# Graph network on one Trainium2 core: the gate network of the sorting stage taken eight tiles at a time, and spread over both rankings

### What is the reference?

```python
# layer 0 (normalised graph convolution)
out_deg = segment_sum(ones, src); in_deg = segment_sum(ones, dst)
msg = features[src] * rsqrt(max(out_deg, 1))[src][:, None]
agg = segment_sum(msg, dst) * rsqrt(max(in_deg, 1))[:, None]
...
# layer 1 (filtered convolution)
gate = silu(edge_attr @ W1.T + b1) @ W2.T + b2          # 40 -> 48 -> 48, per edge
ei = emb[atom_z[src]]; ej = emb[atom_z[dst]]
gate = gate + sum(ei * (ej @ adaptW.T), axis=-1, keepdims=True)
cw = where(distances < CUTOFF, 0.5 * (cos(pi * distances / CUTOFF) + 1), 0)
mj = node_mult[dst]
msg = gate * h[dst] * (cw * mj)[:, None]
agg = segment_sum(msg, src)
...
x = layernorm(x + layer(x))                              # after each of four layers
```

### What does the change do?

A gate step now takes the eight tiles of a unit. The attributes of two groups of four tiles lie one above the other on 80 partitions, the first weights stand twice on the diagonal of an 80x96 matrix, the second weights twice on that of a 97x96 matrix. A step is one product of 512 columns and four products of 96 columns. Eight steps lie ahead of the first counts, six ahead of the first ranking, one after each third unit of it, three ahead of the second ranking, one after each third unit of that, and what is left behind it. The row of ones is set by GpSimd and no longer by a DMA. In the degree work TensorE issues the element products of the four tiles before (`types(k - 1)`) ahead of the degree products of the new four, and the one-hot rows of 128 columns are compared with a float16 line. The attributes are laid out for this on the host.

```diff
--- before.py
+++ after.py
@@ -180,16 +180,17 @@
 def load_constants(nc, keep, d):
 
     c = {}
-    spec = dict(ident=[P, P], before=[P, P], ones=[P, P], spare=[P, 1], w0=[2 * (D + 1), 2 * D], f1=[NA, D],
-                f1b=[D, 1], f2=[D + 1, D], 
+    spec = dict(ident=[P, P], before=[P, P], ones=[P, P], spare=[P, 1], w0=[2 * (D + 1), 2 * D], f1=[2 * NA, 2 * D],
+                f1b=[2 * D, 1], f2=[2 * D + 1, 2 * D], 
                 gamma1=[P, D], beta1=[P, D], rb2=[P, D],
                 w3=[2 * (D + 1), 2 * D], gamma3=[P, D], beta3=[P, D], zline=[P, NZ],
-                rline=[P, NR], mean=[P, D], scale3=[P, D], upper=[P, P], lane=[P, P],
+                rline=[P, NR], mean=[P, D], scale3=[P, D], upper=[P, HI], lane=[P, P],
                 hline=[P, HI], lline=[P, LO], jcol=[P, 4])
     for name, shape in spec.items():
         c[name] = keep.sb(name, shape)
     c["wline"] = keep.sb("wline", [P, NW], F16)
     c["identb"] = keep.sb("identb", [P, P], BF16)
+    c["lane16"] = keep.sb("lane16", [P, P], F16)
     for name in ("r1a", "r1b", "r1c", "r2a", "r2b", "r2c"):
         c[name] = keep.sb(name, [KS, NR * D], BF16)
     for name in ("pairs_a", "pairs_b", "pairs_c"):
...
@@ -206,21 +207,26 @@
         placed, split, emptied = s.sem("placed"), s.sem("split"), s.sem("emptied")
         pt = s.ps([P, 512])
         block = ctx.enter_context(nc.Block())
-        loads = [("f1", d["f1"]), ("f1b", d["f1b"].unsqueeze(1)),
-                 ("embT", d["embT"]), ("adT", d["adT"]),
+        loads = [("embT", d["embT"]), ("adT", d["adT"]),
                  ("gamma1", d["gamma1"].partition_broadcast(P)), ("beta1", d["beta1"].partition_broadcast(P)),
                  ("rb2", d["rb2"].partition_broadcast(P)), ("gamma3", d["gamma3"].partition_broadcast(P)),
                  ("beta3", d["beta3"].partition_broadcast(P))]
 
-        N_LOADS = len(loads) + 10 + 5 * NR
+        N_LOADS = len(loads) + 8 + 8 + 5 * NR
 
         @block.sync
         def _(sp):
             for name, src in loads:
                 sp.dma_start(c[name][:, :], src).then_inc(landed, 16)
 
-            sp.wait_ge(emptied, 2)
-            for name, block in (("f2", 0), ("w0", 0), ("w0", 1), ("w3", 0), ("w3", 1)):
+            sp.wait_ge(emptied, 4)
+            for i in range(2):
+                cols = slice(i * D, (i + 1) * D)
+                sp.dma_start(c["f1"][i * NA:(i + 1) * NA, cols], d["f1"]).then_inc(landed, 16)
+                sp.dma_start(c["f1b"][cols, :], d["f1b"].unsqueeze(1)).then_inc(landed, 16)
+                sp.dma_start(c["f2"][cols, cols], d["f2"]).then_inc(landed, 16)
+                sp.dma_start(c["f2"][2 * D:2 * D + 1, cols], d["f2b"].unsqueeze(0)).then_inc(landed, 16)
+            for name, block in (("w0", 0), ("w0", 1), ("w3", 0), ("w3", 1)):
                 top, cols = block * (D + 1), slice(block * D, (block + 1) * D)
                 sp.dma_start(c[name][top:top + D, cols], d[name]).then_inc(landed, 16)
                 sp.dma_start(c[name][top + D:top + D + 1, cols], d[name + "b"].unsqueeze(0)).then_inc(landed, 16)
...
@@ -412,9 +422,9 @@
         row = [s.sb(f"row{r}", [P, NT], I32) for r in range(2)]
         zw = s.sb("zw", [P, NW], BF16)
         early = s.sb("early", [P, 8 * FOUR * NW // 4 + FOUR * P])
-        attr = [early[0:NA, k * FOUR * P:(k + 1) * FOUR * P] for k in range(2)]
-        hidden = [early[0:D + 1, (2 + k) * FOUR * P:(3 + k) * FOUR * P] for k in range(2)]
-        gate = [early[:, 4 * FOUR * P + k * FOUR * D:4 * FOUR * P + (k + 1) * FOUR * D] for k in range(2)]
+        attr = [early[0:2 * NA, k * FOUR * P:(k + 1) * FOUR * P] for k in range(2)]
+        hidden = [early[0:2 * D + 1, (2 + k) * FOUR * P:(3 + k) * FOUR * P] for k in range(2)]
+        gate = [early[:, 4 * FOUR * P + k * STEP * D:4 * FOUR * P + (k + 1) * STEP * D] for k in range(2)]
         half = early[:, :].bitcast(BF16)
         woh = [half[:, k * FOUR * NW:(k + 1) * FOUR * NW].rearrange("p (i w) -> p i w", i=FOUR) for k in range(3)]
         poh = [half[:, 3 * FOUR * NW + k * FOUR * P:3 * FOUR * NW + (k + 1) * FOUR * P].rearrange(
...
@@ -456,8 +466,9 @@
         U, K, B = len(units), len(fours), len(banks)
         halves = {k: ragged(n, FOUR) for k, (_, n) in enumerate(units)}
         half_at = [sum(len(halves[i]) for i in range(k)) for k in range(U + 1)]
-        first, second = 10, 20
-        third = first + second + U
+        first, second, every = 8, 6, 3
+        third = first + second + U // every
+        fourth = third + 3
 
         def landed(sems, k):
 
...
@@ -467,14 +478,10 @@
         def _(sp):
             sp.dma_start(dst[:, :], d["dst_pad"].rearrange("(p t) -> p t", p=P)).then_inc(dst_loaded, 16)
             sp.dma_start(src[:, :], d["src_pad"].rearrange("(p t) -> p t", p=P)).then_inc(src_loaded, 16)
-            for b in range(2):
-                sp.dma_start(hidden[b][D:D + 1, :].rearrange("p (t e) -> p t e", t=FOUR),
-                             along(c["ones"][0:1, :], FOUR)).then_inc(ones_placed, 16)
-
             def attr_load(k):
-                t0, n = fours[k]
                 wait(sp, hidden_mult, k - 1)
-                sp.dma_start(attr[k % 2][:, 0:n * P], d["attr"][:, t0 * P:(t0 + n) * P]).then_inc(attr_loaded[k % 2], 16)
+                sp.dma_start(attr[k % 2][:, :], d["attr"][:, k * FOUR * P:(k + 1) * FOUR * P]).then_inc(
+                    attr_loaded[k % 2], 16)
 
             attr_load(0)
             attr_load(1)
...
@@ -482,12 +489,12 @@
             sp.dma_start(norm[:, :], d["norm"].rearrange("(p t) -> p t", p=P)).then_inc(pay_loaded, 16)
             sp.dma_start(near[:, :], d["dist"].rearrange("(p t) -> p t", p=P)).then_inc(dist_loaded, 16)
             sp.dma_start(z[:, :], d["z"].rearrange("(p w) -> p w", p=P)).then_inc(z_loaded, 16)
-            for k in range(K):
-                t0, n = fours[k]
+            for k in range(U):
+                t0, n = units[k]
                 sp.wait_ge(gate_copied, k + 1)
                 sp.dma_start(d["gate"].rearrange("(p t) c -> p (t c)", p=P)[:, t0 * D:(t0 + n) * D],
                              gate[k % 2][:, 0:n * D]).then_inc(gate_stored[k % 2], 16)
-                if k + 2 < K:
+                if k + 2 < U:
                     attr_load(k + 2)
             for r in range(2):
                 sp.wait_ge(based, r + 1)
...
@@ -662,7 +671,7 @@
                 wait(dve, p_turned, k - 1)
                 wait(dve, degreed, k - 2)
                 for i in range(n):
-                    v.tensor_scalar(poh[k % 2][:, i, :], c["lane"][:, :], st_["p"][:, t0 + i:t0 + i + 1], None,
+                    v.tensor_scalar(poh[k % 2][:, i, :], c["lane16"][:, :], st_["p"][:, t0 + i:t0 + i + 1], None,
                                     ALU.is_equal)
                     last = v.tensor_scalar(woh[k % 3][:, i, :], c["wline"][:, :], st_["w"][:, t0 + i:t0 + i + 1],
                                            None, ALU.is_equal)
...
@@ -678,7 +687,7 @@
                                            accum_out=extra[:, t0 + i, 3:4]).then_inc(z_picked, 1)
 
             for b in range(2):
-                dve.wait_ge(gate_stored[b], 16 * len(range(b, K, 2)))
+                dve.wait_ge(gate_stored[b], 16 * len(range(b, U, 2)))
             dve.wait_ge(ab_ready, 2)
             for k in range(K):
                 hots(k)
...
@@ -703,22 +712,20 @@
         @block.tensor
         def _(pe):
             t = nc.tensor
-            pe.wait_ge(ones_placed, 32)
+            pe.wait_ge(ones_placed, 2)
 
             def gates(k):
 
-                if k < K:
-                    _, n = fours[k]
+                if k < U:
                     pe.wait_ge(attr_loaded[k % 2], 16 * (k // 2 + 1))
                     wait(pe, silued, k)
-                    t.matmul(ps[0:D, 6, 0:n * P], c["f1"][:, :], attr[k % 2][:, 0:n * P], start=True,
+                    t.matmul(ps[0:2 * D, 6, 0:FOUR * P], c["f1"][:, :], attr[k % 2][:, :], start=True,
                              stop=True).then_inc(hidden_mult, 1)
                 if k:
-                    _, n = fours[k - 1]
                     pe.wait_ge(silued, k)
                     wait(pe, gate_copied, k - 1)
-                    for i in range(n):
-                        last = t.matmul(ps[:, 7, i * D:(i + 1) * D], hidden[(k - 1) % 2][:, i * P:(i + 1) * P],
+                    for i in range(FOUR):
+                        last = t.matmul(ps[:, 7, i * 2 * D:(i + 1) * 2 * D], hidden[(k - 1) % 2][:, i * P:(i + 1) * P],
                                         c["f2"][:, :], start=True, stop=True)
                     last.then_inc(gate_mult, 1)
 
...
@@ -769,8 +776,8 @@
                     if k + 1 < U:
                         turn(r, k + 1)
                     look(r, k)
-                    if at is not None:
-                        gates(at + k)
+                    if k % every == every - 1 and at + k // every <= U:
+                        gates(at + k // every)
 
             for k in range(first):
```

(58 more changed lines are left out.)

### What does the profiler show before the change?

The page is one execution under the profiler, slowest core; times in us unless marked ns, Lnnn a source line. Parts: engine busy times, 40 slices in busy tenths (PEclk is TensorE's granted clock), DMA queues, the critical chain, the costliest instruction groups (busy, mean ns, idle before and its releaser), DMA issues. The chain is left out here.

```text
span 5656.9 us, 61270 instructions
## 1 busy us (share of the span) xinstructions
PE 3195.0 (56%) x18269; PEld 2526.8 (45%) x18269; DVE 3447.8 (61%) x8948; ACT 1093.4 (19%) x2473; POOL 2702.8 (48%) x2440
## 2 busy tenths in 40 slices
PE   4688585554266655355554426666666664666710
PEld 2355362222056654355554424444444654666710
DVE  4333676666444437767779966666666784444389
ACT  2123231111000002100015543333333010000211
POOL 0047877666477752477740027772000007776224
PEclk9999997656555555565555558888888555555555
DMA  1011011111411142122212211110000231111203
GB/s 29 26 29 29 24 18 25 35 35 33 153 18 19 19 20 88 62 40 39 39 31 48 50 40 20 20 20 6 1 1 1 90 113 21 19 19 18 69 25 111
DMA packets 296017, 212.83 MB, mean 38 GB/s; under 512 B 213670, under 2 KB 264824, under 8 KB 295712
## 3 DMA queue, kind: packets, MB, share of 16 engines
q1 hardware_dynamic: 151872, 90.45, 6.7%
q0 software_dynamic: 75072, 50.40, 5.7%
q10 hardware_dynamic: 68768, 68.25, 3.6%
HBM read 129.37 MB, written 79.43 MB: 37 GB/s over the span
## 5 line engine op out<-in xcount | busy, mean ns | idle before, releaser
L1061 POOL DMA_INDIRECT last_rows<-tmp_table,keep_take x391 | 426.0, 1089 | 934.2 <-SPq L1153 815.3
L1061 POOL DMA_INDIRECT l_rows<-tmp_table,keep_take x391 | 388.8, 994 | 564.9 <-POOLq L172 446.1
L519 POOL DMA_INDIRECT tmp_sorted<-sort_pay,sort_row x391 | 439.5, 1124 | 419.5 <-DVE sort_row L620 300.6
L1061 POOL DMA_INDIRECT gcn_rows<-tmp_table,keep_take x391 | 429.0, 1097 | 174.8 <-issue 118.9
L1061 POOL DMA_INDIRECT l_rows<-tmp_table,l_take x391 | 430.5, 1101 | 149.4 <-issue 118.8
L531 POOL DMA_INDIRECT tmp_sorted<-sort_cnt,sort_row x391 | 383.3, 980 | 189.9 <-issue 113.7
L598 DVE SCALAR_TENSOR_TENSOR sort_run<-psum,keep_before 128x128 f32<-128x128 f32 x782 | 172.5, 286 | 350.5 <-PE psum L761 350.5
L1419 PE MATMUL psum<-keep_identb,rel_parts 128*105 128x128 bf16 x1564 | 144.0, 245 | 399.2 <-issue 331.4
L1082 DVE TENSOR_TENSOR l_acc<-l_acc,psum 128x49 f32 (+2 forms) x1222 | 268.1, 219 | 164.8 <-PE psum L1125 8.9
L1344 DVE TENSOR_REDUCE rel_best<-psum 128x96 f32<-128x768 f32 x196 | 184.9, 956 | 238.6 <-PE psum L1429 238.6
L676 DVE SCALAR_TENSOR_TENSOR sort_run<-psum,sort_early 128x392 f32<-128x392 f32 x391 | 197.9, 562 | 217.0 <-PE psum L811 217.0
(11 more groups left out here) (328 smaller groups left out, 8936.9 us busy)
## 6 DMA issues: line engine op xcount, KB each, us to landing
flt_gate<-tmp_sorted SPq DMA_DIRECT2D x48, 208.0 KB, 2.4
tmp_table<-n_row ACTq DMA_DIRECT2D x14, 700.0 KB, 3.3
n_x<-tmp_table SPq DMA_DIRECT2D x28, 350.0 KB, 3.3
tmp_table<-sort_hot ACTq DMA_DIRECT2D x14, 686.0 KB, 4.2
sort_hot<-in_x ACTq DMA_DIRECT2D x14, 672.0 KB, 6.6
n_x<-in_x SPq DMA_DIRECT2D x14, 672.0 KB, 4.7
tmp_table<-l_acc ACTq DMA_DIRECT2D x28, 336.0 KB, 5.1
n_x<-tmp_table SPq DMA_DIRECT2D x28, 336.0 KB, 3.0
```

The costliest lines, as they stand in the source:

```text
L519: nc.gpsimd.indirect_dma_start(out=d["sorted"], in_=pay[:, t, :], in_offset=None, out_offset=bass.IndirectOffsetOnAxis(ap=row[0][:, t:t + ...
L1061: self.nc.gpsimd.indirect_dma_start(out=self.msgs[:, j * self.S:(j + 1) * self.S], out_offset=None, in_=table, in_offset=bass.IndirectOffs ...
```

### How fast was the old version?

| what | value |
|---|---|
| time, median of 3 executions | 5656.55 us (5655.66 to 5666.09) |
| profiled execution | 5658.85 us, span 5656.9 us |
| busy share of the span | PE 56%, PE weight loads 45%, DVE 61%, ACT 19%, POOL 48% |
| first ranking | 254.6 to about 574 us |
| second ranking | about 750 to 868 us |
| granted TensorE clock, 50 us stretches from 0 to 850 us | 1.00 of full speed |
| granted TensorE clock, 850 to 900 us; 950 to 1000 us; 1450 to 1500 us | 0.84; 0.64; 0.53 |

### Faster or slower?

The edit saved 4.0% of the run time.

The changed kernel takes 5429.12 us (median; 5427.08 to 5434.48), against 5656.1 us of the kernel before: a ratio of 0.9598, 95% interval 0.9582 to 0.9615, so 227 us less. The profiled span fell from 5656.9 to 5428.0 us, by 228.9. Of these, 225.0 us lie in the sorting stage: the next stage's first load is issued at 1298.0 us instead of 1523.0. What follows took 4133.9 us and takes 4130.0, a difference that means nothing: in the runs of the experiments it takes 4126.8 to 4135.3.

A forecast was written before the change was run, and what follows sets the result against it. The prediction took the sorting stage to be bound by a chain that hands over several times, from the first key's counts to GpSimd's scatters. Savings of 123 + 70 + 40 = 233 us gave 5424 us, range 5395 to 5480.

The forecast's parts named there:

- an earlier start of GpSimd's first scatter: Head of the sorting stage: GpSimd's first scatters start near 218 instead of 341.9 us, 123 us earlier.
- a second scatter without waits: GpSimd's second scatter loses its 76.2 us of waits, keeps some 7 for contention: 70 us saved.
- the scaled node rows hidden under the last scatters: Sorting stage's end: most of the 50 us tail (1473 to 1523) hides under the last scatters, 40 us saved.
- two steps fewer lie ahead of them: Ahead of the first key's counts: two gate steps fewer give 9 us.
- The first ranking's pace: First ranking: 3.7 us a unit, so 13 units take 48 us before GpSimd's scatters start.
- The gate step in every third of them: First ranking: a gate step of about 4.3 us on TensorE falls on every third unit.
- The steps ahead of the ranking: Ahead of the first ranking: six bigger gate steps of about 7.6 us fit under the scan.
- The slack behind the first scatter: Second ranking, with gates, ends near 630 us, well before 776, when the first scatter ends: slack of 150 us.
- contention with VectorE: GpSimd's second scatter: some 7 us of the 76.2 us of waits are kept for contention.
- The other side: GpSimd's descriptors slowed by VectorE's fast operations and TensorE's early clock fall lose all 233 us: about 5670; given little chance.

### Why was the prediction right, and what it mis-sized?

**Forecast and outcome.** The forecast was 5424 us (range 5395 to 5480) as the sum of three savings: 123 us from an earlier start of GpSimd's first scatter, 70 us from a second scatter without waits, 40 us from the scaled node rows hidden under the last scatters. The kernel takes 5429.12 us. The three terms measured 123.4 (341.9 to 218.5 us), 60.0 (second scatter 571.0 to 511.0 us) and 41 (from the last scatter's start to the next stage's load 51.4 us before, 10.0 after). That is 225 us in the sorting stage. The other 4 us lie outside it, where runs differ by as much.

**The main cause.** GpSimd's two scatters of 391 tiles, run back to back, are the stage's critical path once the ranking lets them begin, so the time falls as they start earlier and wait less. The start moves the end nearly one for one: with a gate step after every unit of the first ranking instead of every third, the first scatter started 42.9 us later, the next stage loaded 38.3 us later and the kernel took 43.3 us more, with the same number of steps and the same TensorE work. The earlier start has two large parts. Six steps of some 7 us under the scan of the counts, instead of 20 of 6.66 us that outlasted it, close the gap of 77 us (177.5 to 254.6 us) between the counts and the ranking. A step after each third unit instead of each one brings 13 units from 87 to 48 us. The remaining 7 us are the counts, ready at 170.2 us and not at 177.5, as two steps fewer lie ahead of them (9 us were forecast).

**The first ranking's pace** was right: 3.7 us a unit of eight tiles were forecast and (218.5 - 170.2)/13 = 3.7 measured. The gate step in every third of them was a little too large in the forecast (4.3 us on TensorE; 3.67 from the start of its first product to the end of its last). The steps ahead of the ranking were too large too (7.6 against 7.05 us), with no effect, since they fit under the scan either way. With a step after every unit the start moved by more than the steps' products: 8 more steps of 3.67 us make 29 us, and the other 13 are waits of some 1.2 us in each step for the load of its attributes, which the changed kernel's steps, one in three units, do not have.

**The slack behind the first scatter** was right, and larger: the second ranking was to end near 630 us and ended at 600, 177 us before GpSimd takes its result. So where the remaining gate steps stand is free: with all of them moved out of the second ranking the kernel took 5429.96 us.

**The second scatter** was the mis-sized term, 60 us and not 70. The 76.2 us of waits did all go, and the prediction allowed 7 us for contention with VectorE. GpSimd's scatters of this part were busy 393.1 us against 383.3 before, 9.8 us more. Another 5.2 us the prediction did not count: the 0.30 us between two issues had passed inside the waits, and now stand by themselves (118.9 us instead of 113.7). The timeline of the kernel after shows where the busy time grew: scatters that begin while VectorE scales a node row take 1.17 to 2.27 us and not 0.97, which adds up to 12.0 us over the 14 multiplications.

```profile
1235.92 0.96 POOL L540 DMA_INDIRECT tmp_sorted<-sort_cnt,sort_row  x1 [0.30 <-issue]
1237.06 1.56 DVE L709 TENSOR_TENSOR sort_hot<-sort_hot,sort_run 128x1344 f32<-128x1344 f32 x1 [2.29 <-DMA sort_hot<-in_x]
1237.19 2.27 POOL L540 DMA_INDIRECT tmp_sorted<-sort_cnt,sort_row  x1 [0.30 <-issue]
1239.76 0.97 POOL L540 DMA_INDIRECT tmp_sorted<-sort_cnt,sort_row  x1 [0.30 <-issue]
```

The scatter of 1237.19 began 0.13 us after the multiplication and ended 0.84 us behind it. Hiding the node rows thus gives back a few microseconds of what it saves: with the old order put back in the changed kernel, and the rows mostly behind the scatters, the second scatter took 503.6 us and not 511.0. The Trainium skill, page "SBUF — State Buffer", section "Who interferes with whom", says that a VectorE instruction with two SBUF inputs contends with a GpSimd instruction that reads SBUF. The multiplication has two such inputs, and the trace agrees (2.27 us instead of 0.97); the cause itself was not tried by an experiment.

**The attribution to the order was too simple.** The prediction gave the new order of products the whole of the 70 + 40 us. The new order alone in the old kernel does bring 106 us (5556.83 against 5662.44), through just that way: the 76.2 us of waits vanish, and the rows hide. But put back in the changed kernel, the old order costs only 36 us (5466.27 against 5429.96, the changed kernel with its last gate steps moved out of the second ranking), and GpSimd waited 0.6 us. With the gates out of the way the second ranking is done long before 777 us, 64 tiles are looked up in advance, and this lead alone covers the old order's 1.45 us a tile against GpSimd's 1.27. So gates and placement (with the small rest of the diff) are worth 196 us (5662.44 - 5466.27), the order alone 106, both together 232: some 70 us could be had from either. What only the order brings, beside the early gates, is the hidden node rows.

Why the order makes the degree work faster shows in the kernel before: the first product of four new tiles waited for VectorE's one-hots (51.2 us between 1100 and 1200), and the lookup products of the four tiles before, which stood behind it in TensorE's order, followed without a wait of their own. VectorE in turn waited 37.8 us for these lookups. How fast the new order is by itself shows in the changed kernel ahead of the second scatter, where no slot holds it back. Two stretches of that, then the same two with the old order put back (columns: stretch, length, busy us and instructions of PE, PEld, DVE, ACT, POOL, granted clock, DMA share, GB/s):

```profile
620.00:630.00 10.00, 6.42 (x33) 3.08 (x34) 10.00 (x43) 1.99 (x5) 7.74 (x8) 0.72 0.03 3
630.00:640.00 10.00, 4.61 (x28) 1.96 (x28) 10.00 (x44) 1.35 (x4) 7.56 (x9) 1.00 0.03 3
...
620.00:630.00 10.00, 3.91 (x16) 1.35 (x14) 7.76 (x32) 0.60 (x1) 7.56 (x9) 0.67 0.03 2
630.00:640.00 10.00, 6.45 (x24) 2.93 (x24) 5.21 (x23) 1.31 (x3) 7.56 (x9) 0.50 0.02 1
```

With the new order VectorE is busy throughout, at a mean granted clock of 0.72 as at 1.00, so it is the order and not TensorE's clock that removes its wait. A slot of eight tiles is filled every 7.7 us (614.56 to 653.02 us for five of them), 3.85 us for four tiles where 3.8 were forecast; with the old order it is every 11.7 us. The Trainium skill, page "TensorE: Matmul & The Clock Gate", section "The mechanism", says that matmuls keep their program order in start and end. The trace agrees, as the lookups stood behind the waiting product in the kernel before.

**How much the doubled weights bring.** The kernel before, with only the new placement and the new order and steps of four tiles, takes 5485.28 us: 178 of the 233 us. The doubled steps bring the other 55, by their number and not at the start of the first scatter (213.3 us with steps of four): 66 steps of four tiles after the first ranking push the end of the second to 811 us, past the 772 at which GpSimd is free. Its second scatter then starts 55.5 us later than in the changed kernel (832.5 against 777.0) and takes as long (511.2 us against 511.0), so nothing is left for the float16 line of the one-hots, which this run does not have either. Another placement of these steps was not tried.

**The other side** that the prediction named was that GpSimd, slowed by VectorE, and TensorE's clock, falling early, eat up all 233 us. The first cost 9.8 us. The second cost nothing that shows: the granted clock was 1.00 up to 600 us, and GpSimd's second scatter waited for nobody.

### What carries over to other kernels?

Ask which engine, once started, runs to the end of a stage at its own pace, and spend the effort on when it starts: filler work belongs under waits that end later anyway, or behind the first portion that this engine needs, not ahead of it. Savings on two feeders of the same engine do not add: compare the pace and the lead of each with the engine's pace, and take the pace as a mean over a hundred microseconds, not from one group. Work moved under the last engine's tail is nearly free, but look at whether it lengthens that engine's instructions.

### What did the runs show of the hardware that was not expected?

- In the second counting work of the kernel after, the scatter issued at 374.77 us, beside VectorE's scan (374.02, 13.21 us) and the cast behind it (387.26, 13.79 us), lasted 26.39 us. The next, issued at 401.47 beside the 27.3 us operation, lasted 27.26 us, instead of 0.97. In the kernel before it was the same (26.37 and 27.38 us), so the busy time of the first scatter stayed at 439 us, some 60 above 391 times its median.
- A step with two groups of four tiles one above the other costs TensorE hardly more than one with a single group: the first product 2.02 us for 96 output rows against 1.94 for 48, and eight passes of 96 columns 1.86 us, against 1.94 for the old eight passes of 48.
- TensorE's granted clock was 1.00 of full speed up to 600 us, 0.50 (the lower of its two levels, 1.2 GHz) in the 50 us in which it did nothing, and 0.67 to 0.73 in the degree work from 800 to 1100 us with 25 to 26 us busy in 50; the kernel before had 0.57 to 0.67 there. GpSimd kept its pace of 40 scatters in 50 us all the same.
